# Moving one transpose and one PSUM copy in the attention-logits loop of a four-layer graph network

## The chip, the cores and the metric

The kernel runs on one core of one Trainium2 chip. The metric is device time in microseconds (us) of one execution. Engines work side by side and meet only at semaphores: TensorE (PE: matmuls and transposes, output in PSUM), VectorE (DVE), ScalarE (ACT), GpSimd (POOL, here issuing gathers), SyncE (SP, issuing the other DMAs).

## The reference

The program is a graph network with 3125 nodes, 103125 edges and 160 features per node (64 scalars and 32 three-vectors), four message-passing layers, each followed by a residual and a layer norm. The change is in the second layer (L1), an attention layer. Its part per edge, cut to what matters here:

```python
msg_s = (s_n @ Ws_src)[src] + (s_n @ Ws_dst)[dst]
msg_v = einsum(v_n, Wv_src)[src] + einsum(v_n, Wv_dst)[dst]
w1 = rbf @ W_rbf
m1_s, m1_v = _cg_tp(msg_s, msg_v, y0, y1, w1[...])     # first tensor product
a = (m1_s @ W_alpha).reshape(e, H, AS_)                # leaky relu, dot: logits
val_s = m1_s @ Ws_val
val_v = einsum(m1_v, Wv_val) * sigmoid(val_s @ Wg)
m2_s, m2_v = _cg_tp(sigmoid(val_s), val_v, y0, y1, w2_...)   # second tensor product
hs = m2_s @ Ws_vlin
hv = einsum(m2_v, Wv_vlin)
h = concatenate([hs, hv])                              # summed over edges later, with alpha
```

`_cg_tp` multiplies scalars and vectors by the edge's harmonics `y0`, `y1` (products, a dot product, a cross product).

## The kernel before

Edges are sorted by destination and padded to 202 groups of 512 edges (4 tiles of 128). The function `attention_logits` goes through the groups one by one and writes the 160 values of `h` per edge to DRAM (`h_d`) and the logits to on-chip memory. Every engine has its own program, written out by hand; a `step(g, s, i)` of it works on several groups at once, and the order of the lines in `step` is the order in which that engine executes. `rounds` unrolls four steps (`U = 4`) in each turn of a hardware loop. `hold(eng, k, sem, value)` is a wait on a semaphore, followed by an increment of another one, both in the engine's own stream.

The data of one group go this way (lines of the kernel before):

- GpSimd gathers two rows per edge (L1111). VectorE's `head` adds them (L1262), waits for the harmonics and for ScalarE's scaled weights `wy` (`wy_ready`) and more, and forms the features `feat` in nine further operations (L1268 to L1282; the last signals `head_ops`).
- TensorE transposes `feat` in three pieces (`turn`, L1169, four 128-edge tiles each) into the single PSUM tile `tps` (`a_tps` in the profile); ScalarE copies each piece to `featT` (L1127). `f_turned` and `f_taken` hand the tile back and forth. Then TensorE applies the first map (L1173, into `scal` and `fv`).
- ScalarE takes sigmoids and such out of `scal` (L1155 to L1160). VectorE's `mid` (L1291 to L1316) forms logits and the second product `z`; ScalarE adds four scaled copies of `vec` to `z` (L1139, after the fifth operation of `mid`).
- TensorE transposes `z` in three pieces into the same `tps`; ScalarE copies them to `zT` (L1152). One step later TensorE applies the second map in four blocks, one per 128-edge tile, three matmuls each (L1173 into `c2`, `a_c` in the profile); the last block signals `c2_ready`.
- ScalarE copies the scalar part of `c2` to `hrow` (L1134, signals `hs_ready`), VectorE's `tail` (L1323, L1327) makes the vector part, and SyncE stores `hrow` after both.
- For a later group TensorE makes `wps` from the edge scalars (L1212), and ScalarE scales it to `wy` (L1147).

In one step, VectorE runs `head(g + 1)`, `mid(g)`, `tail(g - 1)`. `tail` starts with waits for `c2_ready` and `hs_ready`, and the next `head` is queued behind it.

Of the kernel before, what the change touches and what calls it, by code (L numbers as in the profile page):

```python
# [25 lines left out]
ACT = mybir.ActivationFunctionType  # L26
AX = mybir.AxisListType

P = 128
TPG = 4  # L30
# [3 lines left out]
S, V = 64, 32  # L34
# [44 lines left out]
def inside(g, n):  # L79
    return not isinstance(g, int) or 0 <= g < n  # L80


def hold(eng, k, sem, value):

    eng.wait_ge(sem, value)
    eng.sem_inc(k.held)
# [901 lines left out]
def attention_logits(nc, k, a):  # L988

    n = k.G  # L990
    U = 4
    HEAD, MID, TAIL = 10, 13, 2
    with ExitStack() as scope:
# [40 lines left out]
        featT = scratch(3, GE)  # L1034
# [25 lines left out]
        def uses(s, i, ahead, of=U):  # L1060

            return i * (U // of) + (s + ahead) // of

        with nc.Block() as block:
# [53 lines left out]
            @block.scalar  # L1118
            def _(act):
                def step(g, s, i):  # L1120
                    o = (s + 1) % 2
                    def take_feat(pieces):
                        if inside(g + 1, n):
                            for q in pieces:
                                m = (96, P, P)[q]
                                hold(act, k, f_turned, (g + 1) * 3 + q + 1)
                                act.activation(featT[0:m, q, :], tps[0:m, :], ACT.Copy).then_inc(f_taken, 1)  # L1127

                    take_feat((0, 1))
                    if inside(g - 1, n):  # L1130
                        if not isinstance(g, int) or g >= 3:
                            hold(act, k, h_out[o], uses(s, i, -1, 2) * 16)
                        hold(act, k, c2_ready, g)
                        act.activation(hrow[:, o, :, 0:S], c2[:, :, 0:S], ACT.Copy).then_inc(hs_ready, 1)  # L1134
                    take_feat((2,))
                    if inside(g, n):
                        hold(act, k, mid_ops, g * MID + 5)
                        for q in range(TPG):
                            ins = act.activation(z[:, s % 2, q, 160:352].rearrange("p (x w) -> p x w", x=3)[:, :, 0:V], vec[:, q, :, :],  # L1139
                                                 ACT.Copy, scale=ybuf[:, s, q, 3:4])  # L1140
                        ins.then_inc(vy_ready, 1)
                    if inside(g + 2, n):
                        b = (s + 2) % U
                        hold(act, k, y_in[b], uses(s, i, 2) * 16 + 16)
                        hold(act, k, w_ready, g + 3)
                        for q in range(TPG):
                            ins = act.activation(wy[:, q, :], wps[:, q, 0:96], ACT.Copy, scale=ybuf[:, b, q, 3:4])  # L1147
                        ins.then_inc(wy_ready, 1)
                    if inside(g, n):
                        for q, m in enumerate((96, P, P)):  # L1150
                            hold(act, k, z_turned, g * 3 + q + 1)
                            act.activation(zT[0:m, q, :], tps[0:m, :], ACT.Copy).then_inc(z_taken, 1)  # L1152
                    if inside(g + 1, n):
                        hold(act, k, c_ready, g + 2)
                        act.activation(gate[:, o, :, :], scal[:, :, 128:160], ACT.Sigmoid)  # L1155
                        act.activation(rect[:, o, :, :], scal[:, :, S:2 * S], ACT.Relu, scale=0.8)
                        act.activation(z[:, o, :, 96:160], scal[:, :, 0:S], ACT.Sigmoid).then_inc(sig_ready, 1)
                        hold(act, k, sig_ready, g + 2)
                        for q in range(TPG):
                            ins = act.activation(z[:, o, q, 0:S], z[:, o, q, 96:160], ACT.Copy, scale=ybuf[:, (s + 1) % U, q, 3:4])  # L1160
                        ins.then_inc(sy_ready, 1)

                rounds(act, n, step, before=2, after=1, lo=U, U=U)

            @block.tensor
            def _(pe):
                def turn(m, src, col, signal):
                    for q in range(TPG):
                        mm = pe.transpose(tps[0:m, q * P:(q + 1) * P], src[:, q, col:col + m], k.ident[:, :])  # L1169
                    mm.then_inc(signal, 1)  # L1170

                def product(q, out, rows, key, srcT, j, start=True, stop=True):
                    return pe.matmul(out, srcT[0:rows, j, q * P:(q + 1) * P], cw[key], start=start, stop=stop)  # L1173

                def step(g, s, i):
                    zz = z[:, s % 2, :, :]
                    if inside(g - 1, n):
                        hold(pe, k, z_taken, g * 3)
                        if not isinstance(g, int) or g >= 2:
                            hold(pe, k, tail_ops, (g - 1) * TAIL)  # L1180
                            hold(pe, k, hs_ready, g - 1)
                    def second_map(q):
                        if inside(g - 1, n):
                            product(q, c2[:, q, 0:P], 96, "L1_c3", zT, 0)
                            product(q, c2[:, q, S:S + P], P, "L1_c4", zT, 1, stop=False)
                            mm = product(q, c2[:, q, S:S + P], P, "L1_c5", zT, 2, start=False)
                            if q == TPG - 1:
                                mm.then_inc(c2_ready, 1)

                    def turn_feat(q):  # L1190
                        if inside(g + 1, n):
                            if q == 0:
                                hold(pe, k, head_ops, (g + 2) * HEAD)
                                turn(96, feat, 0, f_turned)
                            else:
                                hold(pe, k, f_taken, (g + 1) * 3 + q)
                                turn(P, feat, (96, 224)[q - 1], f_turned)

                    second_map(0)
                    second_map(1)  # L1200
                    turn_feat(0)
                    second_map(2)
                    turn_feat(1)
                    second_map(3)
                    turn_feat(2)
                    if inside(g + 2, n):
                        o = s % 2
                        if isinstance(g, int) and g == -2:
                            pe.wait_ge(wready, 1)
                        hold(pe, k, ein_in[o], uses(s, i, 2, 2) * 48 + 48)  # L1210
                        for q in range(TPG):
                            mm = pe.matmul(wps[:, q, 0:224], ein[:, o, q * P:(q + 1) * P], wr_pair[:, :], start=True, stop=True)  # L1212
                        mm.then_inc(w_ready, 1)
                    if inside(g + 1, n):
                        hold(pe, k, f_taken, (g + 2) * 3)
                        if not isinstance(g, int) or g >= 0:
                            hold(pe, k, mid_ops, g * MID + 3)
                            hold(pe, k, sig_ready, g + 1)
                    for q in range(TPG):
                        if inside(g + 1, n):  # L1220
                            product(q, scal[:, q, 0:160], 96, "L1_c0", featT, 0)
                            product(q, fv[:, q, :], P, "L1_c1", featT, 1, stop=False)
                            mm = product(q, fv[:, q, :], P, "L1_c2", featT, 2, start=False)
                            if q == TPG - 1:
                                mm.then_inc(c_ready, 1)
                        if q < 3 and inside(g, n):
                            if q == 0:
                                hold(pe, k, mid_ops, (g + 1) * MID)
                                hold(pe, k, sy_ready, g + 1)
                                hold(pe, k, vy_ready, g + 1)  # L1230
                                turn(96, zz, 0, z_turned)
                            else:
                                hold(pe, k, z_taken, g * 3 + q)
                                turn(P, zz, (96, 224)[q - 1], z_turned)

                pe.wait_ge(small_loaded, 16 * 5)
                pe.matmul(scal[0:96, 0, 0:V], valT[:, :], wg[:, :], start=True, stop=True).then_inc(gprod, 1)
                rounds(pe, n, step, before=2, after=1, lo=U, U=U)
# [747 lines left out]
```

## Time and profile before

| | |
|---|---|
| median of 3 runs | 7323.62 us (7319.05 to 7327.13) |
| the profiled execution | 7319.05 us, span 7317.3 us, granted clock 0.857 on average |
| busy share of the span | TensorE 69%, VectorE 72%, ScalarE 29%, GpSimd 56% |
| attention-logits stage | about 1600 to 4036 us of the span |
| its groups | 202 |

Times in the rows are microseconds from the start of the span. `PE` is TensorE's matmul side; a transpose is a MATMUL there. `DVE` is VectorE and `ACT` ScalarE. A float32 matmul has two records, a transpose one. In rows in order of time, neighbours of one kind are merged (`x4`), and what stands in brackets is the idle time of that engine just before the row and what, by the profile, ended it. Operations of an engine overlap a little, so an operation's start plus its duration can lie after the next one's start. The granted clock (PEclk) is the share of TensorE's full speed; 1.00 is 2.4 GHz and 0.50 is 1.2 GHz. `acc` and `a_buffer` are the names of working memory from which most tiles of this stage are cut, so many operands carry these names.

### The profile page before, as it was taken

The page shows a single profiled execution, that of the slowest core. Times are in us where ns is not written, and L with a number is a line of the kernel's source. Part 1 is how long each engine was busy: PE and PEld are TensorE (multiplying, and loading weights), DVE is VectorE, ACT ScalarE, POOL GpSimd, SP SyncE. Part 2 cuts the span into 40 slices and gives each one's busy share as a digit, 9 for nine tenths or more (in the row PEclk, how much of TensorE's full clock was granted, in tenths as well). Part 3 has the DMA queues.
Part 4 walks back from the last instruction along what each step waited for, and adds up shares of the span by engine and source line. Part 5 has one row for each costly group of instructions (what it writes and reads, how often), then busy time and mean ns, then how long its engine had stood idle before and what let it go on. Part 6 is the DMA issues. An engine that isn't in the chain of part 4 may idle for free. (4 is left out here: it accounts for less than half of the span.)

```text
span 7317.3 us, 164120 instructions
## 1 busy us (share of the span) xinstructions
PE 5067.5 (69%) x45291; PEld 3908.3 (53%) x45292; DVE 5281.2 (72%) x12565; ACT 2113.8 (29%) x5722; POOL 4131.0 (56%) x4048
## 2 busy tenths in 40 slices
PE   1766666578888888888888466766666667556665
PEld 0344444437777777777777455634444453444444
DVE  3577777449999999999999566457777744666664
ACT  3000000116666666666666100100000011000101
POOL 0577777027777776777775000047777714777770
PEclk9988888759999999999999688867888876776777
DMA  5233333024433333433433244123333312222221
GB/s 183 70 89 90 88 90 89 21 85 123 120 117 117 118 118 116 119 117 116 119 117 92 74 127 127 54 68 90 90 90 90 89 35 66 77 77 77 77 78 38
DMA packets 530289, 684.56 MB, mean 94 GB/s; under 512 B 140978, under 2 KB 386674, under 8 KB 530072
## 3 DMA queue, kind: packets, MB, share of 16 engines
q0 software_dynamic: 193920, 384.17, 19.1%
q1 hardware_dynamic: 336280, 299.27, 13.3%
q8 instruction: 48, 0.79, 0.0%
q14 instruction: 41, 0.34, 0.0%
HBM read 579.88 MB, written 103.21 MB: 93 GB/s over the span
## 5 line engine op out<-in xcount | busy, mean ns | idle before, releaser
L829 POOL DMA_INDIRECT e_rows<-tab,e_idx x2424 | 2360.4, 974 | 957.4 <-issue 673.2
L1111 POOL DMA_INDIRECT acc<-tabx,a_idx x1616 | 1722.6, 1066 | 969.5 <-issue 554.3
L874 PE MATMUL e_wps<-e_w,e_hidT 64*128 64x192 f32 (+1 forms) x4848 | 801.3, 465 | 1006.3 <-DVE e_hidT L953 1004.2
L874 PEld LDWEIGHTS e_wps<-e_w,e_hidT 64*128 64x128 f32 x4848 | 544.1, 253 | 1215.7 <-DVE e_hidT L953 1094.5
L859 PE MATMUL e_win<-e_feat,e_ohy 128*32 128x96 f32 (+1 forms) x19392 | 1030.4, 330 | 72.9 <-DVE e_feat L947 69.6
L859 PEld LDWEIGHTS e_win<-e_feat,e_ohy 128*32 128x32 f32 x19392 | 710.5, 131 | 383.9 <-issue 191.5
L938 DVE TENSOR_TENSOR e_feat<-e_wps,e_rows 128x256 f32<-128x256 f32 x606 | 257.4, 425 | 887.6 <-DMA e_rows<-tab,e_idx 833.4
L1173 PE MATMUL a_c<-acc,a_buffer 128*128 128x128 f32 (+1 forms) x4848 | 656.8, 278 | 111.6 <-ACT a_buffer L1152 111.5
L947 DVE TENSOR_TENSOR e_feat<-e_wps,e_rows 128x384 f32<-128x384 f32 (+1 forms) x1616 | 720.9, 498 | 0.0
L1173 PEld LDWEIGHTS a_c<-acc,a_buffer 128*128 128x128 f32 (+1 forms) x4848 | 590.5, 192 | 144.3 <-issue 144.3
L848 ACT ACTIVATE e_idx<-src 128x4 int32 (+1 forms) x606 | 123.1, 205 | 1880.0 <-DMA e_rows<-tab,e_idx 1834.2
L378 POOL MEMSET acc<- 128x16261 f32 x3 | 41.0, 13652 | 956.4 <-POOLq L140 956.4
L1173 PE MATMUL a_scal<-acc 96*128 96x160 f32 x1616 | 369.5, 310 | 179.2 <-ACT acc L1127 177.0
L1173 PE MATMUL a_fv<-acc 128*128 128x128 f32 x3232 | 493.5, 275 | 0.0
L1127 ACT ACTIVATE acc<-a_tps 128x512 f32<-128x512 f32 (+1 forms) x606 | 360.8, 595 | 394.8 <-PE a_tps L1169 394.7
L1152 ACT ACTIVATE a_buffer<-a_tps 128x512 f32<-128x512 f32 (+1 forms) x606 | 360.9, 595 | 389.2 <-PE a_tps L1169 360.9
L1647 PE MATMUL s_win<-s_hin,s_ohx 128*128 128x161 f32 x1616 | 344.4, 371 | 180.9 <-DVE s_ohx L1680 172.4
L844 ACT ACTIVATE e_tanh<-e_hid 128x512 f32<-128x512 f32 x303 | 180.9, 597 | 932.2 <-PE e_hid L883 536.0
L1173 PEld LDWEIGHTS a_fv<-acc 128*128 128x128 f32 x3232 | 446.5, 191 | 0.0
L1169 PE MATMUL a_tps<-ident_sb,acc 128*128 128x128 f32 (+1 forms) x2424 | 377.0, 278 | 96.5 <-ACT acc L1127 82.8
L1169 PE MATMUL a_tps<-ident_sb,a_buffer 128*128 128x128 f32 (+1 forms) x2424 | 376.2, 278 | 63.9 <-DVE a_buffer L1316 3.2
L1647 PEld LDWEIGHTS s_win<-s_hin,s_ohx 128*128 128x128 f32 x1616 | 297.3, 239 | 228.1 <-issue 227.4
(245 smaller groups left out, 8879.1 us busy)
## 6 DMA issues: line engine op xcount, KB each, us to landing
h_d<-a_buffer SPq DMA_DIRECT2D x202, 320.0 KB
s_hin<-h_d SPq DMA_DIRECT2D x202, 320.0 KB, 3.2
e_rows<-tab,e_idx POOLq DMA_INDIRECT x2424
e_ein<-in_e64T SPq DMA_DIRECT2D x202, 128.0 KB
acc<-tabx,a_idx POOLq DMA_INDIRECT x1616
a_ein<-e_part SPq DMA_DIRECT2D x404, 48.0 KB
e_ein<-e_part SPq DMA_DIRECT2D x202, 96.0 KB
e_part<-s_parts SPq DMA_DIRECT2D x36, 404.0 KB, 3.1
```

Source lines behind the costliest of these rows:

```text
L829: pool.indirect_dma_start(out=rows[:, s, t, :], out_offset=None, in_=k.tab0, in_offset=bass.IndirectOffsetOnAxis(ap=idx[:, s, t:t + 1], ax ...
L844: act.activation(tanh[:, :], hid[:, :], ACT.Tanh, scale=silu_scale / 2).then_inc(tanh_ready, 1)
L859: mm = pe.matmul(win[NB * y:NB * (y + 1), s, 0:many * V], ohy[:, s, t, y, :], feat[:, s, t, first:first + (many - 1) * pitch + 1:pitch, :] ...
L874: mm = pe.matmul(wps[:, e, 2 * u + j, 0:WC], hidT[half, edges], w2[half, :], start=True, stop=True)
L938: v.tensor_tensor(f[:, :, slot("A0"):slot("A0") + 2, :], planar(w[:, :, 0:S]), planar(r[:, :, 0:S]), ALU.mult)
L947: ins = v.tensor_tensor(f[:, :, slot(field):slot(field) + (many - 1) * pitch + 1:pitch, :], over(w[:, :, wc:wc + V], 2, many), planar(r[:, ...
L1111: pool.indirect_dma_start(out=rows[:, b, q, :], out_offset=None, in_=table, in_offset=bass.IndirectOffsetOnAxis(ap=idx[:, b, end, q:q + 1] ...
L1127: act.activation(featT[0:m, q, :], tps[0:m, :], ACT.Copy).then_inc(f_taken, 1)
L1152: act.activation(zT[0:m, q, :], tps[0:m, :], ACT.Copy).then_inc(z_taken, 1)
L1169: mm = pe.transpose(tps[0:m, q * P:(q + 1) * P], src[:, q, col:col + m], k.ident[:, :])
L1173: return pe.matmul(out, srcT[0:rows, j, q * P:(q + 1) * P], cw[key], start=start, stop=stop)
L1647: mm = pe.matmul(win[:, o, 0:W], ohx[:, o, t, :, :].rearrange("p q n -> p (q n)"), hin[:, u, t, :], start=t == 0, stop=t == TPG - 1)
```

## The change

On TensorE, the order within a step of the second map's four blocks and the three feature transposes changes. Before: block 0, block 1, transpose 0, block 2, transpose 1, block 3, transpose 2. After: block 0, transpose 0, block 1, transpose 1, block 2, transpose 2, block 3.

On ScalarE, the copy of the scalar part of `c2` (with its two waits) changes place. Before it stands between the second and the third copy of transposed features. After, it stands behind the third of these copies and behind the four scaled copies of `vec`.

```diff
-                    take_feat((0, 1))
-                    if inside(g - 1, n):
-                        if not isinstance(g, int) or g >= 3:
-                            hold(act, k, h_out[o], uses(s, i, -1, 2) * 16)
-                        hold(act, k, c2_ready, g)
-                        act.activation(hrow[:, o, :, 0:S], c2[:, :, 0:S], ACT.Copy).then_inc(hs_ready, 1)
-                    take_feat((2,))
+                    if inside(g + 1, n):
+                        for q, m in enumerate((96, P, P)):
+                            hold(act, k, f_turned, (g + 1) * 3 + q + 1)
+                            act.activation(featT[0:m, q, :], tps[0:m, :], ACT.Copy).then_inc(f_taken, 1)
                     if inside(g, n):
                         hold(act, k, mid_ops, g * MID + 5)
                         for q in range(TPG):
...
                         ins.then_inc(vy_ready, 1)
+                    if inside(g - 1, n):
+                        if not isinstance(g, int) or g >= 3:
+                            hold(act, k, h_out[o], uses(s, i, -1, 2) * 16)
+                        hold(act, k, c2_ready, g)
+                        act.activation(hrow[:, o, :, 0:S], c2[:, :, 0:S], ACT.Copy).then_inc(hs_ready, 1)
...
-                    def second_map(q):
+                    for q in range(TPG):
                         if inside(g - 1, n):
                             product(q, c2[:, q, 0:P], 96, "L1_c3", zT, 0)
...
-                    def turn_feat(q):
-                        if inside(g + 1, n):
+                        if q < 3 and inside(g + 1, n):
                             if q == 0:
                                 hold(pe, k, head_ops, (g + 2) * HEAD)
                                 turn(96, feat, 0, f_turned)
...
-                    second_map(0)
-                    second_map(1)
-                    turn_feat(0)
-                    second_map(2)
-                    turn_feat(1)
-                    second_map(3)
-                    turn_feat(2)
```

TensorE's order in one step, before. `a_c` is the output of the second map (three matmuls are one block), `a_tps` the shared tile of the transposes:

```order
L1173 MATMUL a_c<-acc,a_buffer 128x128 x6
L1169 MATMUL a_tps<-ident_sb,acc 96x128 x4
L1173 MATMUL a_c<-acc,a_buffer 128x128 x3
L1169 MATMUL a_tps<-ident_sb,acc 128x128 x4
L1173 MATMUL a_c<-acc,a_buffer 128x128 x3
L1169 MATMUL a_tps<-ident_sb,acc 128x128 x4
L1212 MATMUL a_wps<-a_wr_pair,a_ein 128x224 x4
```

And the same place after (line numbers are those of the changed kernel):

```order
L1168 MATMUL a_c<-acc,a_buffer 128x128 x3
L1164 MATMUL a_tps<-ident_sb,acc 96x128 x4
L1168 MATMUL a_c<-acc,a_buffer 128x128 x3
L1164 MATMUL a_tps<-ident_sb,acc 128x128 x4
L1168 MATMUL a_c<-acc,a_buffer 128x128 x3
L1164 MATMUL a_tps<-ident_sb,acc 128x128 x4
L1168 MATMUL a_c<-acc,a_buffer 128x128 x3
L1197 MATMUL a_wps<-a_wr_pair,a_ein 128x224 x4
```

One block went from ahead of the first transpose to behind the last one.

ScalarE's order in one step, before. The copy out of `a_c` is the moved one; those out of `a_tps` are the feature copies, the one of 128x3x32 x4 is that of `vec`, and the one from `a_wps` makes `wy`:

```order
L1127 ACTIVATE acc<-a_tps 96x512
L1127 ACTIVATE acc<-a_tps 128x512
L1134 ACTIVATE a_buffer<-a_c 128x4x64
L1127 ACTIVATE acc<-a_tps 128x512
L1139 ACTIVATE a_buffer<-a_buffer,acc 128x3x32 x4
L1147 ACTIVATE acc<-a_wps,acc 128x96 x4
```

And after:

```order
L1125 ACTIVATE acc<-a_tps 96x512
L1125 ACTIVATE acc<-a_tps 128x512 x2
L1129 ACTIVATE a_buffer<-a_buffer,acc 128x3x32 x4
L1136 ACTIVATE a_buffer<-a_c 128x4x64
L1142 ACTIVATE acc<-a_wps,acc 128x96 x4
```

The copy out of `a_c` moved past five activations.

## Rows read from the trace of the kernel before

**Rows 1.** Busy times of three stretches; columns as in the first line.
```profile
core 0: us, PE busy (x) PEld busy (x) DVE busy (x) ACT busy (x) POOL busy (x), PEclk, DMA share, GB/s
...
2000.00:2800.00 800.00, 657.08 (x5097) 587.15 (x5095) 760.21 (x1745) 524.53 (x1475) 572.34 (x539) 1.00 0.40 118
...
4300.00:4400.00 100.00, 65.75 (x312) 56.66 (x311) 62.97 (x157) 0.00 (x0) 0.00 (x0) 0.83 0.47 129
...
1604.00:1611.00 7.00, 3.44 (x15) 2.54 (x16) 2.03 (x6) 1.26 (x3) 5.48 (x6) 0.50 0.36 108
```

**Rows 2.** The head's second VectorE operation, all 202: first and last start.
```profile
L1268 DVE TENSOR_TENSOR acc<-acc x202: 424/426/454, 1601.4 to 4002.0; 128x256 f32<-128x256 f32 x101
```

**Rows 3.** Waits from 1650 to 4000 us: in total, times, longest.
```profile
PE a_c L1173 <- ACT a_buffer L1152: 108.9, 197, 0.7
...
DVE acc L1268 <- DVE acc L1262: 80.5, 189, 0.5
```

**Rows 4.** TensorE in order of time, one group: start, duration, operation.
```profile
2800.60 1.58 PE L1173 MATMUL a_c<-acc,a_buffer 96*128 96x128 f32 x12 [0.54 <-ACT a_buffer L1152]
2802.01 0.60 PE L1169 MATMUL a_tps<-ident_sb,acc 128*96 128x128 f32 x4
...
2803.47 0.63 PE L1169 MATMUL a_tps<-ident_sb,acc 128*128 128x128 f32 x4 [0.19 <-ACT acc L1127]
...
2806.87 0.51 PE L1173 MATMUL a_scal<-acc 96*128 96x160 f32 x2 [0.88 <-ACT acc L1127]
...
2812.51 0.35 PE L1173 MATMUL a_c<-acc,a_buffer 96*128 96x128 f32 x1 [0.55 <-ACT a_buffer L1152]
```

**Rows 5.** ScalarE in order of time, the same group.
```profile
2802.74 0.59 ACT L1127 ACTIVATE acc<-a_tps 96x512 f32<-96x512 f32 x1 [0.54 <-PE a_tps L1169]
...
2804.90 0.38 ACT L1134 ACTIVATE a_buffer<-a_c 128x256 f32<-128x256 f32 x1
2805.73 0.60 ACT L1127 ACTIVATE acc<-a_tps 128x512 f32<-128x512 f32 x1 [0.44 <-PE a_tps L1169]
2806.22 1.16 ACT L1139 ACTIVATE a_buffer<-a_buffer,acc 128x96 f32<-128x96 f32 x4
2807.28 1.01 ACT L1147 ACTIVATE acc<-a_wps,acc 128x96 f32<-128x96 f32 x4
```

**Rows 6.** VectorE in order of time, this group and the next one's turn.
```profile
2800.65 0.56 DVE L1282 TENSOR_TENSOR acc<-a_wps,acc 128x384 f32<-128x384 f32 x1
...
2806.14 0.54 DVE L1323 TENSOR_TENSOR a_buffer<-a_c,acc 128x384 f32<-128x384 f32 x1
2806.83 0.56 DVE L1327 TENSOR_TENSOR a_buffer<-a_buffer,a_c 128x384 f32<-128x384 f32 x1
2807.45 1.09 DVE L1262 TENSOR_TENSOR acc<-acc 128x896 f32<-128x896 f32 x1
2808.82 0.43 DVE L1268 TENSOR_TENSOR acc<-acc 128x256 f32<-128x256 f32 x1 [0.28 <-DVE acc L1262]
...
2812.57 0.56 DVE L1282 TENSOR_TENSOR acc<-a_wps,acc 128x384 f32<-128x384 f32 x1
...
2818.69 0.55 DVE L1327 TENSOR_TENSOR a_buffer<-a_buffer,a_c 128x384 f32<-128x384 f32 x1
2819.16 1.16 DVE L1262 TENSOR_TENSOR acc<-acc 128x896 f32<-128x896 f32 x1
```

**Rows 7.** The start of the stage, VectorE, TensorE and ScalarE in order of time.
```profile
1605.13 0.56 DVE L1282 TENSOR_TENSOR acc<-a_wps,acc 128x384 f32<-128x384 f32 x1
...
1605.83 1.06 PE L1169 MATMUL a_tps<-ident_sb,acc 128*96 128x128 f32 x4 [11.34 <-DVE acc L1282]
...
1607.02 0.59 ACT L1127 ACTIVATE acc<-a_tps 96x512 f32<-96x512 f32 x1 [11.37 <-PE a_tps L1169]
```

**Rows 8.** The end of the stage, ScalarE and VectorE in order of time.
```profile
4034.80 0.38 ACT L1134 ACTIVATE a_buffer<-a_c 128x256 f32<-128x256 f32 x1 [5.93 <-PE a_c L1173]
4035.22 0.56 DVE L1323 TENSOR_TENSOR a_buffer<-a_c,acc 128x384 f32<-128x384 f32 x1 [10.87 <-ACT a_buffer L1134]
```

**Rows 9.** TensorE in the stage that collects `h`, one place.
```profile
4322.74 1.34 PE L1647 MATMUL s_win<-s_hin,s_ohx 128*128 128x161 f32 x8 [1.67 <-DVE s_ohx L1680]
```

More of the change, by code:

```diff
@@ L1121, in step @@
                     o = (s + 1) % 2
-                    def take_feat(pieces):
-                        if inside(g + 1, n):
[L1124 to L1127, printed above, removed]
-                    take_feat((0, 1))
-                    if inside(g - 1, n):
-                        if not isinstance(g, int) or g >= 3:
-                            hold(act, k, h_out[o], uses(s, i, -1, 2) * 16)
-                        hold(act, k, c2_ready, g)
-                        act.activation(hrow[:, o, :, 0:S], c2[:, :, 0:S], ACT.Copy).then_inc(hs_ready, 1)
-                    take_feat((2,))
+                    if inside(g + 1, n):
+                        for q, m in enumerate((96, P, P)):
+                            hold(act, k, f_turned, (g + 1) * 3 + q + 1)
+                            act.activation(featT[0:m, q, :], tps[0:m, :], ACT.Copy).then_inc(f_taken, 1)
                     if inside(g, n):
@@ L1188, in second_map @@
                                 mm.then_inc(c2_ready, 1)
-                    def turn_feat(q):
-                        if inside(g + 1, n):
+                        if q < 3 and inside(g + 1, n):
                             if q == 0:
```

## The prediction, on record before the result was known

> **What bounds the kernel now.** I read the views in this order: the busy times by stretch, the waits of the attention-logits stage, then the instructions of one group in order of time on TensorE, ScalarE and VectorE. The change touches only the stage that runs from about 1600 to 4036 us of the span [rows 2, 8]. Its steady part has a period of (4002.0 - 1601.4) / 201 = 11.94 us per group [rows 2]. In it VectorE is busy 95% of the time and TensorE, at a granted clock of 1.00, 82% [rows 1]. So VectorE looks like the bound, but its one repeated gap says otherwise: 80.5 us in 189 waits, 0.43 each, in front of L1268 [rows 3]. The row blames VectorE's own L1262, yet L1268 starts at 2808.82, and ScalarE's L1147 ends at 2807.28 + 1.01 = 2808.29, 0.53 before [rows 5, 6]. A bare wait of VectorE for itself takes 0.15: L1323 ends at 2806.68 and L1327 starts at 2806.83 [rows 6]. L1268 stands behind four waits, and after the one for ScalarE (`wy_ready`) the remaining ones still have to be gone through. TensorE shows the same 0.55 after ScalarE's last copy, before every `a_c` block [rows 4].
>
> What closes first is therefore a ring without VectorE: six transposes per group share one tile, `a_tps`, and each must wait until ScalarE has copied out the one before. TensorE waits 197 times for the copy L1152 [rows 3]. VectorE has about 0.43 - 0.15 = 0.28 us of air per group.
>
> **The change, part by part.** No instruction is added or removed; two things are moved in each of some 200 groups.
>
> First, on TensorE the first feature transpose stands behind one second-map block instead of two, and the last block stands behind the last transpose. From the first block (2800.60) to the first transpose (2802.01) there are 1.41 us for two blocks [rows 4], so the transpose could come 0.70 earlier. It also needs VectorE's L1282. At the start of the stage, where only that wait decides, L1282 starts at 1605.13 and the transpose at 1605.83, 0.70 later [rows 7]. In steady state the distance is 2802.01 - 2800.65 = 1.36 [rows 4, 6]. So it can move up by 0.66 against VectorE, and then VectorE's head binds it. Between two transposes there is one block now as before, so the pitch stays. The last block ends about 1.3 us after the last transpose starts, still before anything that needs it. Its cost there is nothing: behind `a_wps` TensorE now idles 0.88 us anyway [rows 4]. It does make `a_c` complete later, but 1 us before ScalarE's moved copy wants it. SyncE's store of the finished rows waits for VectorE's tail as before and moves with it.
>
> Second, on ScalarE the copy of the scalar part (L1134) leaves the gap between the second and third feature copy and goes behind the third copy and the four copies of L1139. This is the costly part. Measured from the first feature copy (2802.74), L1134 starts now at +2.16. The third copy starts at +2.99; L1139 follows it by 0.49, and what is behind L1139 starts 1.06 after it [rows 5]. So L1134 will start at 2.99 + 0.49 + 1.06 = +4.54, which is 2.38 later, of which the earlier transpose gives back 0.66. Net: 1.72 later against VectorE's head. Who waits for it? VectorE's tail, L1323, which comes right after the mid part in VectorE's order, and behind it in the same queue the next head. Now L1134 ends at 2805.28 and L1323 starts at 2806.14 [rows 5, 6]; the handover itself takes 4035.22 - 4035.18 = 0.04 in the one place of the stage where L1323 really waits for it [rows 8]. That is 0.82 of slack. So L1323 will be 1.72 - 0.82 = 0.90 late in every group. The 0.28 before L1268 goes in exchange, because L1147 moves back by at most L1134's own 0.38 and is 0.66 earlier by the transposes. Net +0.62 per group.
>
> The same as a ring, in its order of time, with the stretch and its row:
> VectorE L1323 to L1327 0.69 [rows 6]; L1327 to L1262, 0.62 where the loop turns and 0.47 in the other three of four groups, mean 0.51 [rows 6]; L1262 to L1268 1.09 to 1.16 + 0.15, say 1.26; L1268 to L1282 3.75; L1282 to the transpose 0.70 [rows 7]; to its copy 0.73 [rows 4, 5]; to the third copy 2.99; to L1139 0.49; to L1134 1.06 [rows 5]; to L1323 0.38 + 0.04 = 0.42 [rows 8]. Sum 12.60 us. Against 11.94 that is +0.66 per group, and 200 groups make +132 us. The profiled execution took 7319.05 us, so the forecast is 7451 us; that execution is 4.6 us below the median of the runs shown, so against the median it would be 7456. I take 7453.
>
> Is another ring longer? VectorE alone: 6.21 (L1323 to L1282) + 5.49 (L1282 to L1323) = 11.70 [rows 6], or 11.94 - 0.28 = 11.66 by its mean air. The transposes' ring: 11.94 - 0.70 + at most 0.38 for L1134 in front of L1147 = 11.62. Both are about 0.9 below 12.60, so neither binds, and the new waits sit at L1323 on VectorE and before the first transpose on TensorE.
>
> What the trace does not show is L1134 behind L1139. The nearest row is L1147 behind L1139, also with two waits between: 1.06 from start to start, the waits covered [rows 5]. If they were not covered, L1134 would start only after L1139's end (1.16) and one more wait (0.15), 1.31: +0.25, which is +50 us. On the other side, a copy that needs less than the pitch would be 0.05 earlier: -10 us. I take 1.06, the same engine in the same place. This gives 7441 to 7501 for the forecast's own case.
>
> **The clock.** TensorE now idles at most 0.88 us at a stretch. In the new order it will idle about 1 us before the first transpose: the `a_c` block starts at about 10.8 us after the last group's first transpose, lasts 0.8, and the next one comes at 12.6. In the collecting stage, with idle stretches up to 1.67 us and TensorE busy 66% of the time, the granted clock averages 0.83, a mix of full (2.4 GHz) and half (1.2 GHz) [rows 1, 9]. Here TensorE would be busy 9.8 / 12.6 = 78%. I expect it to stay at 1.00. At half clock, as at the start of the stage, a run of transposes and the way to its copy take 1607.02 - 1605.83 = 1.19 us instead of 0.73 [rows 1, 4, 5, 7].
> The Trainium skill (TensorE: Matmul & The Clock Gate, Part 4: PE-mode transpose) says that transposes do not count as busy for the clock like matmuls do. By that rule the idle before a run of transposes is worse than it looks, and this is why the clock is a rival below with more than a token chance. The trace so far speaks against it: six runs of transposes per group, the first two 1.46 us apart and the third followed closely by 0.88 of idle, stand in a stage whose granted clock is 1.00 [rows 1, 4].
>
> **Rivals.**
> Rival 1, faster: VectorE is the bound and nothing new binds it. The earlier transpose takes the air out before L1268, and L1134 comes out in time. Then the period is 11.66: -0.28 x 200 = -56, 7263 us. For it: VectorE's 95% and its one repeated gap. Against it: L1134 would have to come out 0.9 us earlier than the sum says. The point that decides: a wait of up to 0.28 at L1323 is paid for by the gap at L1268, and any longer one makes the kernel slower.
> The Trainium skill (Perfetto Trace Analysis, Identifying the Most-Contended Engine and Optimization Strategy) says to take the engine of highest occupancy and close the gaps on it. By that rule the result is this rival's; the rows put against it are those of the 0.82 slack.
> Rival 2, no change: L1134 is late by only about the 0.28 that is freed, for instance because ScalarE gets through L1139 earlier than its pitch shows. It needs 0.62 us that no row offers. 7319 us.
> Rival 3, slower still: the granted clock falls in this stage too, as in the collecting stage. There 0.83 means a third of the time at half clock. Three transposes in the ring at +0.46 each are 1.38 us; a third of it is 0.47 per group, +94 on top of 7451: 7545 us.
>
> **How the numbers follow.** Forecast 0.78; rival 1 0.07; rival 2 0.04; rival 3 0.11. The forecast's own range is 7441 to 7501. For 8 in 10 I widen it a little downward and toward a partly fallen clock: 7436 to 7525, which leaves out rivals 1 and 2 and the dearer half of rival 3. The bound between a change and none is 0.2%, about 15 us, what a measurement of this kernel can tell. Slower than that: 0.78 + 0.11 = 0.89; within it 0.04; faster 0.07.
>
> **What would show it.** In the changed kernel VectorE should wait about 0.9 us before the tail's first operation in nearly each of 200 groups, put down to ScalarE's copy of `a_c`, and the gap before the head's second operation should shrink to 0.15. The first feature transpose should start 0.70 after L1282 starts, put down to VectorE. The period should be 12.6 us. ScalarE's copy of `a_c` should start 1.06 after the first of the four scaled copies. I am wrong if that copy ends before VectorE is through the mid part, if the transposes do not come earlier, or if the granted clock of the stage is under 1.00.

## The result, and the profile after

The changed kernel is slower: 7500.35 us median of 4 runs (7488.12 to 7508.49), against 7325.38 (7319.05 to 7330.31) for the kernel before. The ratio is 1.0235, 95% interval 1.0223 to 1.0248. The forecast was 7453 us, the range 7436 to 7525.

The profiled execution took 7521.82 us, 21 above that median. Its stage of attention logits can be compared with [rows 2]:

```profile
L1253 DVE TENSOR_TENSOR acc<-acc x202: 424/425/427, 1607.2 to 4182.6; 128x256 f32<-128x256 f32 x101
```

This is the head's second operation on VectorE (L1268 before): (4182.6 - 1607.2) / 201 = 12.81 us per group, against 11.94. The stage is 174.8 us longer between these two starts, which is as much as the medians differ by (175). The two profiled executions differ by 203; the rest of it lies ahead of and behind this stage, in work that the change doesn't touch.

Waits from 1650 to 4100 us (in total, times, longest), to be read against [rows 3]:

```profile
DVE a_buffer L1308 <- ACT a_buffer L1136: 220.3, 191, 1.9
PE a_tps L1164 <- DVE acc L1267: 208.8, 192, 1.2
...
PE a_c L1168 <- ACT a_buffer L1147: 105.6, 191, 0.7
```

Two large waits are new. VectorE's tail (L1308) waits in every group for ScalarE's copy of `a_c` (L1136), and TensorE's first feature transpose waits for VectorE's head. The gap in front of the head's second operation, 80.5 us before, is in the list no more. Here is one group in order of time; first VectorE, against [rows 6]:

```profile
2804.12 0.56 DVE L1267 TENSOR_TENSOR acc<-a_wps,acc 128x384 f32<-128x384 f32 x1
...
2810.51 0.56 DVE L1308 TENSOR_TENSOR a_buffer<-a_c,acc 128x384 f32<-128x384 f32 x1 [0.93 <-ACT a_buffer L1136]
2811.21 0.55 DVE L1312 TENSOR_TENSOR a_buffer<-a_buffer,a_c 128x384 f32<-128x384 f32 x1
2811.68 1.08 DVE L1247 TENSOR_TENSOR acc<-acc 128x896 f32<-128x896 f32 x1
2812.92 0.42 DVE L1253 TENSOR_TENSOR acc<-acc 128x256 f32<-128x256 f32 x1
```

ScalarE in the same group, against [rows 5]:

```profile
2805.57 0.59 ACT L1125 ACTIVATE acc<-a_tps 96x512 f32<-96x512 f32 x1 [1.26 <-PE a_tps L1164]
...
2808.55 0.60 ACT L1125 ACTIVATE acc<-a_tps 128x512 f32<-128x512 f32 x1 [0.90 <-PE a_tps L1164]
2809.05 1.16 ACT L1129 ACTIVATE a_buffer<-a_buffer,acc 128x96 f32<-128x96 f32 x4
2810.11 0.37 ACT L1136 ACTIVATE a_buffer<-a_c 128x256 f32<-128x256 f32 x1
2810.37 1.03 ACT L1142 ACTIVATE acc<-a_wps,acc 128x96 f32<-128x96 f32 x4
```

The copy of `a_c` starts 4.54 after the first feature copy and 1.06 after the first scaled copy. VectorE's tail starts 0.40 after it (0.42 was taken from [rows 8]) and waits 0.93. TensorE, against [rows 4], in this group and in the next one:

```profile
2802.71 0.91 PE L1168 MATMUL a_c<-acc,a_buffer 96*128 96x128 f32 x6 [0.55 <-ACT a_buffer L1147]
2804.82 0.61 PE L1164 MATMUL a_tps<-ident_sb,acc 128*96 128x128 f32 x4 [1.21 <-DVE acc L1267]
...
2806.30 0.63 PE L1164 MATMUL a_tps<-ident_sb,acc 128*128 128x128 f32 x4 [0.20 <-ACT acc L1125]
...
2815.40 0.91 PE L1168 MATMUL a_c<-acc,a_buffer 96*128 96x128 f32 x6 [0.55 <-ACT a_buffer L1147]
2817.36 0.61 PE L1164 MATMUL a_tps<-ident_sb,acc 128*96 128x128 f32 x4 [1.06 <-DVE acc L1267]
2817.81 1.23 PE L1168 MATMUL a_c<-acc,a_buffer 96*128 96x128 f32 x6
2818.84 1.08 PE L1164 MATMUL a_tps<-ident_sb,acc 128*128 128x128 f32 x4
2819.72 1.49 PE L1168 MATMUL a_c<-acc,a_buffer 96*128 96x128 f32 x6
2821.00 0.85 PE L1164 MATMUL a_tps<-ident_sb,acc 128*128 128x128 f32 x4
```

The transpose starts 0.70 after VectorE's L1267 (2804.12), as forecast, and TensorE idles 1.21 us before it. From this transpose to the next group's first are 2817.36 - 2804.82 = 12.54 us. But in the next group something else happens: the same transposes take 1.08 instead of 0.63. The granted clock shows why (busy times by stretch, columns as in [rows 1]):

```profile
2818.20:2821.60 3.40, 3.40 (x19) 3.33 (x18) 3.40 (x11) 1.10 (x2) 2.79 (x3) 0.51 0.29 80
...
2000.00:2800.00 800.00, 645.50 (x4745) 575.46 (x4744) 706.77 (x1618) 473.83 (x1375) 530.47 (x500) 0.96 0.38 109
```

For 3.4 us TensorE has the lower of its two clocks (1.2 GHz), after the two idle stretches of 0.55 and 1.06 us around one block of `a_c`. These stretches are not enough by themselves: the group before has 0.55 and 1.21 in the same places, and its transposes stay at full speed. Over the stage the granted clock is 0.96, where it was 1.00. VectorE's tail shows the price in that group:

```profile
2823.93 0.56 DVE L1308 TENSOR_TENSOR a_buffer<-a_c,acc 128x384 f32<-128x384 f32 x1 [1.80 <-ACT a_buffer L1136]
```

1.80 us of waiting instead of 0.93. ScalarE's feature copies in that group:

```profile
2818.11 0.59 ACT L1125 ACTIVATE acc<-a_tps 96x512 f32<-96x512 f32 x1 [1.10 <-PE a_tps L1164]
2820.06 0.60 ACT L1125 ACTIVATE acc<-a_tps 128x512 f32<-128x512 f32 x1 [1.36 <-PE a_tps L1164]
2821.98 0.60 ACT L1125 ACTIVATE acc<-a_tps 128x512 f32<-128x512 f32 x1 [1.33 <-PE a_tps L1164]
```

They come 1.95 and 1.92 apart, and 1.49 in the group before. By the starts of L1247, of the 181 groups away from the ends of the stage, 133 have no half clock in them and take 12.59 us on average; 48 have it and take 13.43.

### The profile page after: what moved, and what is told of

It is laid out like the page before. It is cut to its first block and busy times, and to the rows that moved or that the text cites. A ratio compares the mean times of both kernels' runs of the same rounds, so it can differ in the third digit from the quotient of the medians.

```text
span 7520.0 us, 164120 instructions
## 1 busy us (share of the span) xinstructions
PE 5187.0 (69%) x45291; PEld 4007.5 (53%) x45292; DVE 5281.7 (70%) x12565; ACT 2066.1 (27%) x5722; POOL 4149.1 (55%) x4048
## 5 line engine op out<-in xcount | busy, mean ns | idle before, releaser
L859 PE MATMUL e_win<-e_feat,e_ohy 128*32 128x96 f32 (+1 forms) x19392 | 1058.0, 338 | 89.5 <-DVE e_feat L947 88.0
L859 PEld LDWEIGHTS e_win<-e_feat,e_ohy 128*32 128x32 f32 x19392 | 728.1, 134 | 414.4 <-issue 206.6
L1168 PE MATMUL a_c<-acc,a_buffer 128*128 128x128 f32 (+1 forms) x4848 | 744.4, 293 | 111.7 <-ACT a_buffer L1147 111.0
L1168 PEld LDWEIGHTS a_c<-acc,a_buffer 128*128 128x128 f32 (+1 forms) x4848 | 657.9, 205 | 144.6 <-issue 144.5
L1164 PE MATMUL a_tps<-ident_sb,acc 128*128 128x128 f32 (+1 forms) x2424 | 414.2, 298 | 292.8 <-DVE acc L1267 229.2
L1164 PEld LDWEIGHTS a_tps<-ident_sb,acc 128*128 128x128 f32 (+1 forms) x2424 | 284.2, 149 | 377.3 <-issue 374.4
```

Source lines behind the costliest of these rows:

```text
L859: mm = pe.matmul(win[NB * y:NB * (y + 1), s, 0:many * V], ohy[:, s, t, y, :], feat[:, s, t, first:first + (many - 1) * pitch + 1:pitch, :] ...
```

## The experiments

The theory under test: the time of a group is the longest ring of waits, that is of operations of which each waits for the one before and which comes back to its start one group later. In the changed kernel that ring goes through ScalarE's copy of `a_c` (12.59 us), and falls of the granted clock, which need TensorE's new idle stretch, add to it. Against it stand: that the move on TensorE costs something by itself, that the late copy is only part of it, and that the slow groups don't come from the clock. Every experiment was timed in 5 or 6 runs beside the kernel before.

**TensorE's order alone.** Of the kernel before only the list of calls on TensorE changes:

```diff
                     second_map(0)
-                    second_map(1)
                     turn_feat(0)
-                    second_map(2)
+                    second_map(1)
                     turn_feat(1)
-                    second_map(3)
+                    second_map(2)
                     turn_feat(2)
+                    second_map(3)
```

> TensorE's new order alone; ScalarE's order is that of the kernel before. Theory (rings of waits): ScalarE's copy of a_c stands before the third feature copy, and the last second-map block now stands behind the third transpose, so that copy waits until 4.23 + 0.13 = 4.36 us after the first transpose, and the third feature copy comes at about 4.65 to 4.7 instead of 3.72. The ring of transposes is then 11.94 - 0.70 + 0.95 = 12.19 us, +0.25 per group, +50 us, ratio 1.007; ScalarE waits for TensorE's a_c in nearly all groups. Rival (the move on TensorE is the good half of the change and the copy the bad half): the transposes are 0.70 earlier, VectorE binds with 11.66, -56 us, ratio 0.992.

Measured: 7380.23 us, ratio 1.0082 (1.0068 to 1.0095). ScalarE in order of time, one group:

```profile
2805.36 0.60 ACT L1127 ACTIVATE acc<-a_tps 128x512 f32<-128x512 f32 x1 [0.90 <-PE a_tps L1169]
2807.52 0.38 ACT L1134 ACTIVATE a_buffer<-a_c 128x256 f32<-128x256 f32 x1 [1.57 <-PE a_c L1173]
2807.80 0.59 ACT L1127 ACTIVATE acc<-a_tps 128x512 f32<-128x512 f32 x1
```

ScalarE sits idle for 1.57 us in front of the copy of `a_c`, since the block that completes it now comes after the third transpose; the third feature copy, which has long been ready, queues behind. The period is (4058.4 - 1598.3) / 201 = 12.24, where 12.19 was expected. TensorE idles 1.19 us at one place of each group here, waiting for the third feature copy, and still keeps the full clock (busy times as in [rows 1]):

```profile
2808.97 0.51 PE L1173 MATMUL a_scal<-acc 96*128 96x160 f32 x2 [1.19 <-ACT acc L1127]
```

```profile
2000.00:3600.00 1600.00, 1284.39 (x9942) 1146.48 (x9940) 1490.92 (x3400) 997.61 (x2881) 1043.16 (x1048) 1.00 0.39 115
```

So this half alone is slower too, but for another reason, which the full change removes by moving the copy: the full change then waits at another place.

**ScalarE's order alone.** TensorE keeps the old order:

```diff
-                    take_feat((0, 1))
-                    if inside(g - 1, n):
-                        ...
-                        act.activation(hrow[:, o, :, 0:S], c2[:, :, 0:S], ACT.Copy).then_inc(hs_ready, 1)
-                    take_feat((2,))
+                    take_feat((0, 1, 2))
                     if inside(g, n):
...
                         ins.then_inc(vy_ready, 1)
+                    if inside(g - 1, n):
+                        ...
+                        act.activation(hrow[:, o, :, 0:S], c2[:, :, 0:S], ACT.Copy).then_inc(hs_ready, 1)
```

> ScalarE's new order alone; TensorE's order is that of the kernel before. Theory: the ring through ScalarE's moved copy, VectorE's tail and head, and the transposes is the same as in the changed kernel, 12.60 us, because TensorE has air before the first transpose and can put one more block (0.70) there; the first transpose still starts 0.70 after L1282. The idle stretch before it shrinks from 1.2 to about 0.5 us, so the granted clock should be 1.00 in the stage and all groups take 12.60: +132 us, ratio 1.018. Rival 1: the groups of 13.4 us of the changed kernel don't come from the clock but from something else behind the late tail; then they are here too and the ratio is 1.023 to 1.024. Rival 2: without the transposes' move the first transpose stays 1.36 after L1282, the period is 13.26, ratio 1.036.

Measured: 7453.64 us, ratio 1.0183 (1.0169 to 1.0197). VectorE in order of time:

```profile
2799.81 0.56 DVE L1281 TENSOR_TENSOR acc<-a_wps,acc 128x384 f32<-128x384 f32 x1
...
2806.20 0.56 DVE L1322 TENSOR_TENSOR a_buffer<-a_c,acc 128x384 f32<-128x384 f32 x1 [0.92 <-ACT a_buffer L1140]
```

TensorE in order of time, the same group:

```profile
2800.51 0.61 PE L1168 MATMUL a_tps<-ident_sb,acc 128*96 128x128 f32 x4 [0.40 <-DVE acc L1281]
```

Busy times of the stage, columns as in [rows 1]:

```profile
2000.00:3600.00 1600.00, 1269.03 (x9668) 1116.39 (x9668) 1444.35 (x3306) 965.07 (x2803) 1095.04 (x1018) 1.00 0.38 111
```

The tail waits 0.92, the transpose starts 0.70 after VectorE's L1281 with one more block ahead of it, the idle stretch is 0.40 and the granted clock 1.00. The period is (4129.5 - 1599.3) / 201 = 12.59, and no group stands out. The copy's new place by itself costs 134 us (7453.64 against 7319.44 for the kernel before, timed beside it), where the forecast had 132; what the full change costs beyond that (1.0235 against 1.0183, some 38 us) comes with TensorE's move.

**The idle stretch filled.** The changed kernel, with block 0 done twice:

```diff
                         if inside(g - 1, n):
-                            product(q, c2[:, q, 0:P], 96, "L1_c3", zT, 0)
-                            ...
+                            for _ in range(2 if q == 0 else 1):
+                                product(q, c2[:, q, 0:P], 96, "L1_c3", zT, 0)
+                                ...
```

> The changed kernel, with the three matmuls of second-map block 0 done twice in a row (the second time writes the same values again), so that TensorE works for 0.70 us more in the idle stretch before the first transpose. Theory: that stretch (1.21 us) is off the ring, so nothing gets longer, and with it the falls of the granted clock in this stage go away: all groups take 12.59 us, none 13.43, the time drops from the changed kernel's 1.0235 to a ratio of 1.018, though TensorE does more. Rival: the groups of 13.43 come from elsewhere (a wait of GpSimd or a DMA) and the clock is only read low: ratio 1.023 to 1.024 or, as more work is done, above.

Measured: 7455.67 us, ratio 1.0183 (1.0169 to 1.0197). TensorE around the stretch, in order of time:

```profile
2806.30 1.58 PE L1168 MATMUL a_c<-acc,a_buffer 96*128 96x128 f32 x12 [0.54 <-ACT a_buffer L1147]
2808.27 0.61 PE L1164 MATMUL a_tps<-ident_sb,acc 128*96 128x128 f32 x4 [0.39 <-DVE acc L1268]
```

Busy times of the stage:

```profile
2000.00:3600.00 1600.00, 1354.13 (x10427) 1200.87 (x10426) 1443.37 (x3307) 965.80 (x2800) 1095.28 (x1018) 1.00 0.38 111
```

TensorE does 202 times three matmuls more, and the kernel is faster than the changed one, by 45 us of the medians (7500.35 to 7455.67) or 38 by the ratios. The idle stretch is 0.39 instead of 1.21, the granted clock is back at 1.00, the period 12.59 ((4124.9 - 1594.4) / 201) in all groups. The order of the work, the loop and the other engines' waits are the changed kernel's, so the groups of 13.43 us come from the clock, and the clock falls only with the long idle stretch there.

**How much the place of the copy costs.** Two more places on ScalarE, with TensorE's new order: ahead of all four scaled copies, and between the second and the third.

```diff
+                    if inside(g - 1, n):
+                        ...
+                        act.activation(hrow[:, o, :, 0:S], c2[:, :, 0:S], ACT.Copy).then_inc(hs_ready, 1)
                     if inside(g, n):
                         hold(act, k, mid_ops, g * MID + 5)
                         for q in range(TPG):
```

> The changed kernel with ScalarE's copy of a_c between the third feature copy and the four scaled copies, instead of behind these. Theory: the copy starts 0.67 after the third feature copy starts, 4.39 after the first transpose, and is done at 4.77; VectorE's tail would start by itself at 4.75, so it waits hardly at all. VectorE's ring is 6.21 + 0.70 + 4.39 + 0.38 + 0.04 = 11.72 us; -0.22 per group, -43 us, ratio 0.994. Rival: what the changed kernel loses is lost through TensorE's order (last block late, idle before the first transpose), and the copy's place is worth little: ratio over 1.01.

```diff
-                        for q in range(TPG):
+                        for q in range(2):
                             ins = act.activation(z[...], vec[:, q, :, :], ACT.Copy, scale=ybuf[:, s, q, 3:4])
+                    ... the copy of c2 with its two waits ...
+                        for q in range(2, TPG):
+                            ins = act.activation(z[...], vec[:, q, :, :], ACT.Copy, scale=ybuf[:, s, q, 3:4])
```

> The changed kernel with ScalarE's copy of a_c behind two of the four scaled copies instead of behind all four. Theory: each scaled copy ahead of it costs its 0.265 us pitch one for one, since the ring goes through the copy: 12.59 - 0.53 = 12.06 us where the clock is full, which lies 0.30 above copy_before_scaled (11.76). +0.12 per group, +25 us, ratio 1.0035 without falls of the clock (TensorE's idle before the first transpose is then about 0.7, so none are expected). Rival: the scaled copies only cost where all four are ahead (a threshold, such as TensorE waiting for them): ratio as copy_before_scaled, 0.996, or as the changed kernel, 1.023.

Measured: ahead of all, 7284.67 us, ratio 0.9956 (0.9942 to 0.9969), and between, 7343.08 us, ratio 1.0031 (1.0019 to 1.0044). The head's second operation in both, in this order:

```profile
L1253 DVE TENSOR_TENSOR acc<-acc x202: 424/425/441, 1597.0 to 3963.9; 128x256 f32<-128x256 f32 x101
```

```profile
L1257 DVE TENSOR_TENSOR acc<-acc x202: 424/424/427, 1597.9 to 4022.4; 128x256 f32<-128x256 f32 x101
```

The periods are 11.78 and 12.06 (11.72 and 12.06 expected), and 12.59 with the copy behind all four (granted clock 1.00 in the two kernels of this section, as in the three before). From two scaled copies ahead to four, the period grows by 0.53, two pitches (distances from start to start) of 0.265; from none to two by 0.28 only. In order of time, ScalarE with none ahead, VectorE with none ahead, and ScalarE with two ahead:

```profile
2807.58 0.60 ACT L1125 ACTIVATE acc<-a_tps 128x512 f32<-128x512 f32 x1 [0.90 <-PE a_tps L1164]
2808.25 0.38 ACT L1130 ACTIVATE a_buffer<-a_c 128x256 f32<-128x256 f32 x1
```

```profile
2808.07 0.55 DVE L1301 TENSOR_TENSOR a_buffer<-a_buffer 128x384 f32<-128x384 f32 x1
2808.67 0.56 DVE L1308 TENSOR_TENSOR a_buffer<-a_c,acc 128x384 f32<-128x384 f32 x1
```

```profile
2813.47 0.60 ACT L1125 ACTIVATE acc<-a_tps 128x512 f32<-128x512 f32 x1 [0.90 <-PE a_tps L1168]
...
2814.49 0.37 ACT L1135 ACTIVATE a_buffer<-a_c 128x256 f32<-128x256 f32 x1
```

With none ahead the copy starts 0.67 after the third feature copy (2808.25 - 2807.58), with two ahead 1.02 (2814.49 - 2813.47). So the first two scaled copies move it by 0.35 and not by 0.53, and that is most of the difference. The ring through the copy still binds with none ahead, though barely: VectorE's tail starts 0.42 after the copy (2808.67 - 2808.25), as in [rows 8], in every group from 2000 to 3600 us, and 0.60 after VectorE's operation before it, where the kernel before takes 0.46 (L1316 at 2805.68, L1323 at 2806.14). This 0.14 is about the distance to 11.78 from 11.65, which VectorE alone needs (next experiment).

**The transposes earlier without the price.** ScalarE as before the change. The last block goes ahead of the third transpose:

```diff
                     second_map(0)
-                    second_map(1)
                     turn_feat(0)
-                    second_map(2)
+                    second_map(1)
                     turn_feat(1)
+                    second_map(2)
                     second_map(3)
                     turn_feat(2)
```

> ScalarE's order of the kernel before. TensorE: block 0, transpose 0, block 1, transpose 1, block 2, block 3, transpose 2. Theory: the first transpose is 0.70 earlier, the third comes 0.46 + 1.41 = 1.87 after the second instead of 1.50, so the ring of transposes is 11.94 - 0.70 + 0.37 = 11.61; the copy of a_c stays in its gap, since the last block is done 0.65 after the second feature copy ends at the latest. VectorE binds with 11.66: -56 us, ratio 0.992. Rival: the ring of transposes isn't what bound the kernel before (VectorE at 95% was): ratio 1.000, period 11.94.

Measured: 7258.02 us, ratio 0.9917 (0.9903 to 0.9930), faster than both kernels. The period is 11.65. The wait in front of the head's second operation, from 1650 to 3900 us:

```profile
DVE acc L1268 <- DVE acc L1262: 8.6, 51, 0.2
```

It is down from 80.5 us in 189 waits [rows 3] to 8.6 in 51. VectorE's work and order are untouched, so VectorE was not the bound of the kernel before, though it was busy 95% of the time; what TensorE's order relieved is the ring of transposes. The same with the extra block one place earlier (block 0, transpose 0, blocks 1 and 2, transpose 1, block 3, transpose 2):

> As block3_before_t2, with the extra block between the first and the second transpose: block 0, transpose 0, block 1, block 2, transpose 1, block 3, transpose 2. Theory: VectorE binds there already (11.63), the ring of transposes has the same sum (one pitch of 1.87 instead of 1.50), so the time is that of block3_before_t2 within 5 us, ratio 0.992. Rival: the ring of transposes and not VectorE is what closes in block3_before_t2, and the place of the block matters: a difference of over 10 us.

Measured: 7260.10 us, ratio 0.9916 (0.9903 to 0.9930), the same. Both orders give the ring of transposes the same sum, so the equal times do not tell by themselves which ring binds. VectorE's busy share does: it is 97% in both (1556.68 and 1555.82 of the 1600 us from 2000 to 3600), so VectorE binds here, and the block's place doesn't show.

## Why the prediction was right, and where it missed

Direction, place and the ring of waits came out as forecast; the clock did not. Point by point:

- The ring through ScalarE's copy: 12.60 us forecast, 12.59 measured in groups with a full clock. Its terms: the copy at +4.54 after the first feature copy (4.54), VectorE's wait 0.93 (0.90), the transpose 0.70 after VectorE's head (0.70), L1308 to L1312 0.70 (0.69).
- The air before the head's second operation is gone. L1253 starts 0.16 after L1247 ends (2811.68 + 1.08 = 2812.76, then 2812.92), so the old gap was the wait for ScalarE and not for VectorE's own addition, which [rows 3] names.
- The unknown, the copy behind four scaled ones: 1.06 was taken from the nearest row with the bound 1.31, and it is 1.06.
- The two other rings: 11.66 for VectorE alone (11.65 and 11.64 measured where it binds), and the ring of transposes, which the order with the last block ahead of the third transpose relieved (both orders with the extra block measured at VectorE's bound, so the 11.62 itself was not measured).
- The step that failed is the clock. The prediction said "I expect it to stay at 1.00", and took 12.60 for every group; it also named a granted clock under 1.00 as a sign of being wrong. The clock was 0.96 to 0.97: 48 of 181 groups had a stretch of half clock, at +0.84 each (13.43 - 12.59), which is 0.84 x 48 / 181 = 0.22 per group and 45 us over 201 groups. 132 + 45 = 177, and 175 were measured. So the forecast's time was 47 us low for this reason, and the true course was the forecast's own ring with a part of rival 3 on top.
- That 7500 also lies within the forecast's own 7441 to 7501 is luck. The upper part of that range stood for a copy that starts 1.31 after the first scaled one; it started at 1.06, and the clock, which this range left out, filled the room. The wider range, up to 7525, did allow for a partly fallen clock.
- Rival 3 was mis-sized too, at +94. It took the clock share of the collecting stage (0.83) and counted all three transposes of the ring at half clock. Here the share of groups was a quarter, and a fallen group cost 0.84, not 1.38, since the half clock covers only part of the ring: in the rows above, the first transpose and its copy are at full speed, and the two pitches of the feature copies together are 3.87 instead of 2.98.
- There was a clue: the idle stretch was worked out as about 1 us, and with the 0.55 before the `a_c` block it comes near what the collecting stage has, where the clock falls [rows 1, 9]. I weighed TensorE's mean share of busy time (78% expected, 81% measured) instead, and that share says little: it is 79% with the copy's move alone and 80% with TensorE's move alone, both at 1.00. The Trainium skill (TensorE: Matmul & The Clock Gate, Part 4: PE-mode transpose) says that transposes don't count as busy for the clock as matmuls do. As a warning that pointed the right way, but the experiments here don't settle it: filling the stretch with matmuls ended the falls, and it would have by either reading.
- Rival 1 (VectorE binds, faster) and the rule to close the gaps on the busiest engine (the Trainium skill, Perfetto Trace Analysis, Identifying the Most-Contended Engine and Optimization Strategy): the gap on VectorE did close in the changed kernel, and it got slower, since a larger wait opened at another place of the same engine. Where the gap closed and no other opened (the last block ahead of the third transpose), the 61 us came that this rival had priced at 56.

## What to carry to other kernels

Before an operation is moved within an engine's order, work out who waits for its result and with how much slack: a copy of 0.38 us, moved 2.4 us back with 0.8 us of slack, cost 134 us over 202 groups, though no engine did more work. Follow the rings of waits through all engines, not the busiest one: the kernel at 95% VectorE was bound by a tile that TensorE and ScalarE handed back and forth. And look at where TensorE's idle stretches lie, not only at its mean share or at the longest of them: when a new wait puts two idle stretches close together, check the granted clock.

## What the runs showed of the hardware

- The granted clock fell in a stage where TensorE never idled over 1.22 us at a time and was busy 81% of it (645.50 of 800 us). It fell after two stretches of 0.55 and 1.06 us with one block of 0.91 between, but not after each such pair: one group in four. With stretches of 0.54 and 0.39 it stayed at 1.00, and so it did with one of 1.19 in each group that stood apart from the one of 0.55 (TensorE's move alone, busy 80%).
- More work on TensorE made the kernel faster: 606 matmuls more, which wrote the same values again, took 38 to 45 us off, by keeping the clock up.
- The falls can keep step with the loop: in the profiled execution they came irregularly in the first 40 or so groups, and from then on every 51.2 us, that is every fourth group (3 x 12.59 + 13.43 = 51.2), so the loss is close to a fixed share. What picks the group stays open, and whether other executions have the same pattern was not looked at.
